# Front stage of a transformer layer: four tokens and two weight rows per partition, and one of four layernorm tiles on ScalarE

## The diff under test

Each partition takes four neighbouring tokens (4 KB in one piece of DRAM) in place of one token of each tile, in the load of x and in the store of the normalised rows, whose DRAM tensor is now in token order. Each partition takes two neighbouring rows of a projection weight (512 bytes in one piece for a head, where it was 256), and a projection is fetched in one 1 MB transfer, where it was two of 512 KB. Row k of a pair goes with column k::2 of x, so the transposes read every second column, here and in the second stage. The tokens of batch 0's transposed copy and of the logits are put back in order by strided copies on ScalarE and VectorE. The last of the four normalisations of a batch moves from VectorE to ScalarE, as Identity with a scale and a shift; VectorE makes the shift with one small instruction. ScalarE does it for batch b + 1 right after it has taken the transposes of batch b, ahead of the logits of batch b - 1.

```diff
@@ -112,33 +113,43 @@
         const_loaded, made = sem("const_loaded"), sem("made")
         stats_done, mean_done, std_done, rstd_done = sem("stats_done"), sem("mean_done"), sem("std_done"), sem("rstd_done")
         xn_done, xt_ready, xt_out = sem("xn_done"), sem("xt_ready"), sem("xt_out")
+        shift_done, last_done = sem("shift_done"), sem("last_done")
         first_hi, first_lo = sem("first_hi"), sem("first_lo")
         lg_ready, al_done, lb_ready, lg_out = sem("lg_ready"), sem("al_done"), sem("lb_ready"), sem("lg_out")
         stage_loaded = [sem(f"stage_loaded{n}") for n in range(8)]
         stage_hi, stage_used = sem("stage_hi"), sem("stage_used")
         shared_hi = sem("shared_hi")
 
-        x_src = ins["L0_attn_x"].rearrange("b (q p) d -> b p q d", p=P)
-        wq_src = ins["L0_attn_Wq"].rearrange("h (k p) d -> k p h d", p=P)
-        wk_src = ins["L0_attn_Wk"].rearrange("h (k p) d -> k p h d", p=P)
-        wv_src = ins["L0_attn_Wv"].rearrange("h (k p) d -> k p h d", p=P)
+        x_src = ins["L0_attn_x"].rearrange("b (p q) d -> b p q d", q=QT)
+        xn_to = dram["xn"].rearrange("b (p q) d -> b p q d", q=QT)
+        wq_src = ins["L0_attn_Wq"].rearrange("h (p k) d -> p h (k d)", k=KD)
+        wk_src = ins["L0_attn_Wk"].rearrange("h (p k) d -> p h (k d)", k=KD)
+        wv_src = ins["L0_attn_Wv"].rearrange("h (p k) d -> p h (k d)", k=KD)
...
         def stage_view(n):
-            return staged[:, n * H * DK:(n + 1) * H * DK].rearrange("p (h d) -> p h d", h=H)
+            return staged[:, n * KD * H * DK:(n + 1) * KD * H * DK].rearrange("p (h k d) -> p h k d", h=H, k=KD)
+
+        def in_order(tokens):
+            return tokens.rearrange("p (t q) -> p t q", q=QT)
+
+        def turned_order(tokens):
+            return tokens.rearrange("p (q t) -> p t q", q=QT)
 
         loads = []
-        for src, which in ((wq_src, 0), (wk_src, 1)):
+        for which in range(2):
             for k in range(KD):
-                loads.append((src[k], stage_view(len(loads)),
+                loads.append((which, stage_view(which)[:, :, k, :],
                               [wqk[:, :, which, hl, k, :].rearrange("p j (h d) -> p j h d", h=2) for hl in range(2)]))
         for k in range(KD):
-            loads.append((wv_src[k], stage_view(len(loads)),
+            loads.append((2, stage_view(2)[:, :, k, :],
                           [wv[:, hl, k, :].rearrange("p (h d) -> p h d", h=H) for hl in range(2)]))
-        loads.append((wo_src, wo_in[:, :, :], [wo[:, hl, :, :] for hl in range(2)]))
+        loads.append((3, wo_in[:, :, :], [wo[:, hl, :, :] for hl in range(2)]))
         HERE = len(loads) - 1
+        fetches = [(src, stage_view(n).rearrange("p h k d -> p h (k d)")) for n, src in enumerate((wq_src, wk_src, wv_src))]
+        fetches.append((wo_src, wo_in[:, :, :]))
...
@@ -149,23 +160,25 @@
                 def load_x(b):
                     if b >= DEEP:
                         sp.wait_ge(xn_done, b - DEEP + 1)
+                        sp.wait_ge(last_done, b - DEEP + 1)
                     sp.dma_start(x_in[b % DEEP][:, :, :], x_src[b]).then_inc(x_loaded[b % DEEP], DMA)
 
                 def store(b):
                     sp.wait_ge(xn_done, b + 1)
-                    sp.dma_start(dram["xn"][b], xn[b % DEEP][:, :, :]).then_inc(xn_stored[b % DEEP], DMA)
+                    sp.wait_ge(last_done, b + 1)
+                    sp.dma_start(xn_to[b], xn[b % DEEP][:, :, :]).then_inc(xn_stored[b % DEEP], DMA)
 
                 load_x(0)
                 sp.dma_start(gate_b[:, :], ins["L0_ffn_gate_b"].rearrange("(a n) -> a n", a=1).broadcast_to([P, E])
                              ).then_inc(const_loaded, DMA)
-                sp.dma_start(gate_w[:, :, :], ins["L0_ffn_gate_w"].rearrange("(k p) e -> p k e", p=P)
+                sp.dma_start(gate_w[:, :, :], ins["L0_ffn_gate_w"].rearrange("(p k) e -> p k e", k=KD)
                              ).then_inc(const_loaded, DMA)
                 for b in range(1, DEEP):
                     load_x(b)
                 for b in range(B):
                     store(b)
-                    if b < len(loads):
-                        sp.dma_start(loads[b][1], loads[b][0]).then_inc(stage_loaded[b], DMA)
+                    if b % 2 == 0 and b // 2 < len(fetches):
+                        sp.dma_start(fetches[b // 2][1], fetches[b // 2][0]).then_inc(stage_loaded[b // 2], DMA)
...
@@ -203,9 +216,14 @@
                             act.wait_ge(lg_ready, b - 1)
                         act.activation(xt[b % 2][:, k, :], xt_ps[b % 2][:, k, :], ACT.Copy).then_inc(xt_out, 1)
 
+                def normalise_last(b):
+                    act.wait_ge(shift_done, b + 1)
+                    act.activation(xn[b % DEEP][:, QT - 1, :], x_in[b % DEEP][:, QT - 1, :], ACT.Identity,
+                                   bias=shift[b % 2][:, 0:1], scale=rstd[b % 2][:, QT - 1:QT]).then_inc(last_done, 1)
+
                 def split(n):
                     view, parts = loads[n][1:]
-                    act.wait_ge(stage_loaded[n], DMA)
+                    act.wait_ge(stage_loaded[loads[n][0]], DMA)
...
@@ -213,24 +231,28 @@
                     act.wait_ge(lg_ready, b + 1)
                     if b >= 2:
                         act.wait_ge(lb_ready, b - 1)
-                    act.activation(al[b % 2][:, :], lg_ps[b % 2][0:E, :], ACT.Copy).then_inc(al_done, 1)
+                    act.activation(al[b % 2][:, :].rearrange("e (p q) -> e p q", q=QT),
+                                   lg_ps[b % 2][0:E, :].rearrange("e (q p) -> e p q", q=QT), ACT.Copy).then_inc(al_done, 1)
 
                 act.wait_ge(made, 5)
                 act.activation(keep["ident_r"][:, :], ident[:, :], ACT.Copy).then_inc(made, 1)
                 deviation(0)
+                normalise_last(0)
                 for b in range(B):
                     if b + 1 < B:
                         deviation(b + 1)
                     take_xt(b)
+                    if b + 1 < B:
+                        normalise_last(b + 1)
                     if b == 0:
                         for k in range(KD):
-                            act.activation(keep["xnt"][0][:, HI, k, :], xt_ps[0][:, k, :], ACT.Copy).then_inc(first_hi, 1)
+                            act.activation(in_order(keep["xnt"][0][:, HI, k, :]), turned_order(xt_ps[0][:, k, :]), ACT.Copy).then_inc(first_hi, 1)
                     else:
...
@@ -255,7 +277,9 @@
                         dve.wait_ge(xn_stored[b % DEEP], b // DEEP * DMA)
                         dve.wait_ge(xt_ready, (b - DEEP + 1) * KD)
                     dve.wait_ge(rstd_done, b + 1)
-                    for q in range(QT):
+                    dve.scalar_tensor_tensor(shift[b % 2][:, 0:1], mean_var[b % 2][:, QT - 1, 0:1], -1.0,
+                                             rstd[b % 2][:, QT - 1:QT], ALU.mult, ALU.mult).then_inc(shift_done, 1)
+                    for q in range(QT - 1):
                         last = dve.tensor_scalar(xn[b % DEEP][:, q, :], x_in[b % DEEP][:, q, :], mean_var[b % 2][:, q, 0:1],
                                                  rstd[b % 2][:, q:q + 1], ALU.subtract, ALU.mult)
                     last.then_inc(xn_done, 1)
...
@@ -294,14 +318,15 @@
             def _(pe):
                 def transposes(b):
                     pe.wait_ge(xn_done, b + 1)
+                    pe.wait_ge(last_done, b + 1)
                     if b >= 2:
                         pe.wait_ge(xt_out, (b - 1) * KD)
                     if b == 2:
                         pe.wait_ge(first_lo, KD)
                     for k in range(KD):
                         for q in range(QT):
-                            last = pe.transpose(xt_ps[b % 2][:, k, q * P:(q + 1) * P].bitcast(F32R),
-                                                turned[b % DEEP][:, q, k * P:(k + 1) * P], keep["ident_r"][:, :])
+                            last = pe.transpose(xt_ps[b % 2][:, k, q * P:(q + 1) * P].bitcast(F32R), turned[b % DEEP][:, q, k::KD],
+                                                keep["ident_r"][:, :])
                         last.then_inc(xt_ready, 1)
...
@@ -437,6 +462,7 @@
         acc_loaded = [sem(f"acc_loaded{r}") for r in range(2)]
         first_added, routed_added = sem("first_added"), sem("routed_added")
         x_src = ins["L0_attn_x"].rearrange("b (q p) d -> b p q d", p=P)
+        xn_rows = dram["xn"].rearrange("b (q p) d -> b p q d", p=P)
         out_d = out.rearrange("b (q p) d -> b p q d", p=P)
...
@@ -787,8 +813,7 @@
                     for k in range(KD):
                         to = take(f"n{k}", u)
                         for q in range(QT):
-                            last = pe.transpose(to[:, q * P:(q + 1) * P].bitcast(F32R), normal[:, q, k * P:(k + 1) * P],
-                                                ident[:, :])
+                            last = pe.transpose(to[:, q * P:(q + 1) * P].bitcast(F32R), normal[:, q, k::KD], ident[:, :])
...
@@ -1395,7 +1420,7 @@
```

(17 more changed lines are left out.)

## The program it belongs to

```python
xn = _layernorm(x, axis=-1)
x = x + _L0_attn_ref(xn, Wq, Wk, Wv, Wo, bo) + _L0_ffn_ref(xn, gate_w, gate_b, ...)

def _layernorm(x, axis=-1, eps=1e-05):
    m = jnp.mean(x, axis=axis, keepdims=True)
    v = jnp.var(x, axis=axis, keepdims=True)
    return (x - m) / jnp.sqrt(v + eps)
...
    router_logits = jax.nn.sigmoid(x @ gate_w + gate_b)
    expert_values, expert_indices = jax.lax.top_k(router_logits, k=TOP_K)
```

## Baseline

| | before |
|---|---|
| time, median of 3 (us) | 2010.85 |
| lowest to highest (us) | 1996.94 to 2021.26 |
| profiled execution, its own time (us) | 2014.18 |
| its span in the profile (us) | 2012.4 |
| PE / DVE / ACT / POOL busy share of the span | 95% / 70% / 61% / 50% |
| mean granted TensorE clock | 0.969 of full speed |

### One profiled run, no edit

The page is one execution under the profiler, slowest core; times in us unless marked ns, Lnnn a source line. Parts: engine busy times, 40 slices in busy tenths (PEclk is TensorE's granted clock), DMA queues, the critical chain, the costliest instruction groups (busy, mean ns, idle before and its releaser), DMA issues.

```text
span 2012.4 us, 53274 instructions
## 1 busy us (share of the span) xinstructions
PE 1908.8 (95%) x20422; PEld 1727.5 (86%) x20422; DVE 1405.3 (70%) x4092; ACT 1232.9 (61%) x3354; POOL 1010.3 (50%) x1506
## 2 busy tenths in 40 slices
PE   5899999999999999999999999999999999999988
PEld 2488888888888898999999999999988888888877
DVE  7678876666666666667666667666666777777775
ACT  4555665666666666666666666666664655555554
POOL 0243456676766643343443433433445666666662
PEclk9989999999999998999999999999998999989999
DMA  9544322434343304545445445455321322323210
GB/s 271 189 158 169 125 65 95 132 103 142 109 132 98 125 26 151 159 158 189 153 146 181 156 151 177 156 176 164 116 69 54 111 85 80 97 69 95 59 55 21
DMA packets 158602, 249.91 MB, mean 124 GB/s; under 512 B 27280, under 2 KB 112528, under 8 KB 158352
## 3 DMA queue, kind: packets, MB, share of 16 engines
q1 hardware_dynamic: 134688, 150.79, 23.0%
q0 software_dynamic: 23664, 95.70, 14.6%
HBM read 151.54 MB, written 94.90 MB: 122 GB/s over the span
## 4 chain that ended last, share of the span: by engine, by line
PE 70%; POOL 10%; DVE 7%; issue 4%; ACT 2%; another core or an unknown queue 2%; DMA 0%; POOLq 0%; DVEq 0%; SPq 0%
PE d_bank L695 13%; PE d_bank L733 12%; PE d_bank L747 10%; PE d_bank L722 9%; POOL d_probs L1346 8%; PE d_bank L763 6%; PE d_bank L708 6%; PE d_bank L821 6%; DVE d_probs L1017 5%; PE d_bank L808 3%; PE d_bank L779 2%; ACT d_probs L890 1%; PE d_bank L831 1%; PE d_bank L768 1%
## 5 line engine op out<-in xcount | busy, mean ns | idle before, releaser
L1346 POOL TENSOR_SCALAR d_probs<-d_probs,d_inverse 128x512 f32<-128x512 f32 (+3 forms) x1024 | 560.9, 563 | 812.2 <-DVE d_inverse L1023 811.2
L890 ACT ACTIVATE d_probs<-d_probs,d_bias 128x512 f32<-128x512 f32 (+3 forms) x1024 | 562.7, 552 | 145.0 <-DVE d_bias L1017 139.4
L1017 DVE CUSTOM_DVE_ANT_0 d_probs<-d_bank,mask 128x512 f32<-128x512 f32 (+3 forms) x1024 | 435.0, 486 | 65.3 <-remote 46.5
L695 PE MATMUL d_bank<-d_xnt,wqk_all 128*128 128x512 f32 x1536 | 417.9, 408 | 21.1 <-issue 14.7
L695 PEld LDWEIGHTS d_bank<-d_xnt,wqk_all 128*128 128x128 f32 x1536 | 277.5, 193 | 76.6 <-issue 17.4
L733 PE MATMUL d_bank<-d_ks,d_qs 64*128 64x512 f32 (+3 forms) x3072 | 308.3, 348 | 11.8 <-issue 8.4
L747 PE MATMUL d_bank<-d_probs_t,d_v 128*64 128x128 f32 x5120 | 309.0, 276 | 0.0
L733 PEld LDWEIGHTS d_bank<-d_ks,d_qs 64*128 64x128 f32 x3072 | 272.6, 205 | 30.8 <-issue 11.8
L747 PEld LDWEIGHTS d_bank<-d_probs_t,d_v 128*64 128x64 f32 x5120 | 278.1, 137 | 17.1 <-issue 5.4
L883 ACT ACTIVATE d_probs_t<-d_bank 128x512 f32<-128x512 f32 (+1 forms) x384 | 189.4, 525 | 159.2 <-PE d_bank L722 107.6
L722 PEld LDWEIGHTS d_bank<-ident_r,d_probs_moved 64*128 64x128 f32 x5120 | 227.5, 136 | 63.8 <-issue 63.4
(11 more groups left out here) (126 smaller groups left out, 2208.2 us busy)
## 6 DMA issues: line engine op xcount, KB each, us to landing
queued_rows<-d_zeros SPq DMA_DIRECT2D x79, 256.0 KB, 2.4
d_x<-queued_rows SPq DMA_DIRECT2D x79, 256.0 KB, 3.1
routed_rows<-d_y SPq DMA_DIRECT2D x79, 256.0 KB
expert_rows<-d_w SPq DMA_DIRECT2D x32, 384.0 KB
a_x_in<-in_L_attn_x SPq DMA_DIRECT2D x16, 512.0 KB, 8.0
xn_rows<-a_xn SPq DMA_DIRECT2D x16, 512.0 KB, 4.9
d_normal<-xn_rows SPq DMA_DIRECT2D x32, 256.0 KB
d_base<-in_L_attn_x SPq DMA_DIRECT2D x32, 256.0 KB
```

What stands on the lines that cost most here:

```text
L695: last = pe.matmul(to[:, :], wqk[:, n % PAIRS, "qk".index(kind), wa, k, :], xnt[n // PAIRS % 2][:, xb, k, :], start=first, stop=(k == KD - ...
L890: act.activation(part, part, ACT.Exp, bias=bias[:, i, h:h + 1], scale=-1.0, accum_out=total[which][:, at % 4:at % 4 + 1]).then_inc(exp_don ...
L1017: dve.tensor_tensor_reduce(out=probs[:, i, h, 0:cols], in0=bank(f"s{fill}", u, h)[:, at * P:at * P + cols], in1=mask[:, T - cols:T], scale ...
L1346: pool.tensor_scalar(part, part, inverse[which][:, at % 4:at % 4 + 1], 1.0, ALU.mult, ALU.mult).then_inc(norm_done, 1)
```

## Expected

The prediction took full DMA engines to bound the front from 20 to 60 us and TensorE its late batches; 6 to 10 us plus 1 or 2 gave 7 to 12 us less, taken as 9: 2002 us, range 1984 to 2017.

## On the chip

The edit cost 0.6% of the run time.

| | before | after |
|---|---|---|
| time, median of 42 runs each (us) | 2010.55 | 2024.69 |
| lowest to highest (us) | 1994.92 to 2033.98 | 2005.59 to 2043.8 |
| ratio, 95% interval | 1 | 1.006 (1.0041 to 1.0079) |
| profiled execution: time, span (us) | 2014.18, 2012.4 | 2008.59, 2006.8 |
| its mean granted TensorE clock | 0.969 | 0.979 |

The changed kernel is 0.6% slower, 8 to 16 us by the interval. Ratios here leave disturbed executions out, while medians take in all. The profiled execution of the changed kernel (2008.59 us) is one of its quickest, with a higher granted clock than that of before (0.979 against 0.969), so its span can't be set against the other's; the durations of single instructions can.

A forecast was written before the change was run, and what follows sets the result against it.

The forecast's parts named there:

- the strided read: Transposes, mostly second stage: reading rows at a stride; even at twice their 252 ns, far cheaper than 41 us of table loads.
- the crowded 40 us: Front, 20 to 60 us, DMA engines full: lighter transfers let six batches save 1 to 1.8 us each, 6 to 10 us.
- ScalarE "has room": Front: ScalarE takes 16 more tiles of about 0.4 us, 6.4 us, and is busy for half of each window.
- The late batches: Front, 60 to 80 us: VectorE loses 4 us net, of which only 1 or 2 count, since TensorE ends these batches.
- The rival named: Front: Identity and root may not share ScalarE's table; 41 us of loads, some 25 showing: 2036 us; over 1% slower: 0.05.

## Afterwards

### Why the prediction was wrong

The forecast was 9 us less, in a range of 1984 to 2017 us; it came out 14 us more, at 2024.69.

**The main cause is the stride in the second stage's transposes.** The change gives each partition two neighbouring weight rows, so the transposes must take every second column of x, also in the second stage, where TensorE is busy for about 95% of the time. A transpose loads its input as weights: 128 straight columns took 140 ns, every second of 256 takes 197 ns. A block of eight transposes grew from 0.72 to 1.17 us, and 15 such blocks make 6.8 us. With the changed kernel's second stage put back to straight columns alone, the kernel took 2040.65 us (ratio 1.0002 to the kernel before, 0.9966 to 1.0039) beside 2040.84 us for the kernel before and 2052.17 us for the changed one (ratio 1.0052, 1.0003 to 1.0101), on the same chip. With only that stride added to the kernel before it took 2056.22 us beside 2043.83 (ratio 1.0098, 1.0057 to 1.0138). The smaller pieces in which the second stage reads the normalised rows back are no rival: they were still in the kernel that took 2040.65 us.

- **The first step that failed: the strided read was named and left out of the sum.** The prediction said that the second stage changes little since its transposes are few, and that a slow strided read "would cost far less" than a rival of which it let 25 us show. There are 120, and 57 ns on each, on the engine that bounds the stage, are 6.8 us: as much as the lower end of the expected gain. The Trainium skill ("TensorE: Matmul & The Clock Gate", section "LDWEIGHTS (loading the stationary operand)") gives a weight load as the number of columns over 1.2, by which 128 columns would take some 107 ns, an estimate. The traces do not agree: the same 128 columns take 140 or 197 ns, by their spacing. The Trainium skill's page "SBUF — State Buffer" (section "Door 1: The DMA port swizzle") holds that up to four fp32 elements of stride are free. The trace does not agree for these loads: a stride of two costs 57 ns more, and the measurement decides.

- **The second step that failed: 6 to 10 us expected from the crowded 40 us, nothing gained.** The prediction said that DMA spaced six batches about 6 us apart, and that with lighter transfers they would follow VectorE's work, 4.5 us a batch. The transfers did get lighter. The same 12.6 MB took 91.4% of the DMA engines' time where it took 105.7%, in 5,021 packets where it took 17,081. (The Trainium skill's page "DMA: Bandwidth & Descriptors", section "Why small descriptors are slow (HBM only)", has small pieces pay a fixed overhead each. The fall agrees.) The 6 us were read from the two longest steps, 6.5 and 6.1 us; the other four were 5.2 to 5.4. VectorE's own work was some 4.7 us of each, and over the six steps it waited 4.3 us for x and 1.2 us for ScalarE's high parts of the weights. In the changed kernel it waited 6.0 us for the high parts in place of both, so batch 10 began at 52.5 to 52.9 us in three executions where it had begun at 52.3 to 53.1 in four. ScalarE's tile waits for VectorE's shift; the weight split stands behind that tile in ScalarE's order; VectorE's split waits for it, and VectorE's next moments and next shift stand behind that. One turn is 5.40 us, five times in a row. With straight columns and the split moved ahead of the tile, into ScalarE's idle 2.2 us, the six batches took 27.1 us, the predicted 4.5 us each, and the second stage began at 76.54 us, where with the change's order it began at 82.92 us. So the work of VectorE was priced well, and what failed was the wait: the gain was there, and ScalarE's order took it. Neither the lighter transfers alone nor the new order alone was run on the kernel before, so how the gain divides between them is open.

- **ScalarE "has room": true in busy time, false in order.** It was busy for about half of each window before. The prediction added up 16 tiles of 0.4 us (they took 0.60) and didn't ask what stands behind them in ScalarE's own queue.

- **The late batches: 1 or 2 us expected, nothing gained.** The prediction had TensorE end them. Before the change VectorE did: it had no idle time there, and TensorE waited 0.3 to 0.6 us a batch for its rows; the step was 3.44 us. VectorE did get faster (with straight columns the step was 3.2 us), but in the changed kernel eight strided transposes took 1.33 us where they had taken 0.88, TensorE became the slower engine, and the step was 3.48 us.

- **The rival named was wrong.** Identity brought no table load between batches: ScalarE loaded two tables in the whole front, both at its start. In the kernel before it had loaded two there as well, where the prediction counted one.

In sum, the second stage began on average 1.6 us later (84.81, 84.53, 82.96 and 82.78 us in four executions with the front unchanged, 85.55, 85.22 and 85.31 in three with it changed), where it was expected 7 to 12 us sooner, and within it the blocks of transposes took TensorE 6.8 us more. That is 8.4 us, the lower end of the measured 8 to 16. What remains is open: the kernel before with the stride alone lost 12 us by its medians, nearly twice what its weight loads add up to, while five transposes for one, which cost TensorE 33 us more strided than straight, lost 8.5 us by medians and, in two profiled executions at the same granted clock, 17.9. That the stride costs time is shown; its size beyond the 6.8 us is not. The direction was missed by the front and the stride together: without the stride in the second stage the kernel was still not the 9 us faster that was forecast, but as fast as before.

### What to carry to other kernels

When a layout change moves a stride from a transfer to an engine, count the instructions that now read it on the engine that bounds each stage: 120 weight loads, each 57 ns longer, cost 6.8 us here, where the better transfers had brought the front's end no sooner. When work moves to an engine with idle time, write down its queue in order and follow who waits for what stands behind the new item; a step that repeated to a hundredth of a microsecond was such a loop here. One execution is not enough for a microsecond: the end of one and the same front differed by 2 us between executions. If the idle time is a wait, fill it with something that needs nothing from the engine waited for.

### What the runs showed of the hardware

- A transpose's weight load of 128 fp32r columns: 140 ns straight, 197 ns at a stride of two elements. In the second stage both durations hardly vary (137 to 143, and 194 to 202), in every kernel run. Other weight loads of 128 columns in the same kernel took 188 to 193 ns without this stride, so the 57 ns are measured for transposes alone.
- The time follows the mean granted TensorE clock closely. Among the executions of the changed kernel one took 2007.85 us at 0.981 and another 2042.19 us at 0.963, about 19 us for each hundredth; a straight line through all 44 gives the same. It fits that the changed kernel's profiled span (2006.8 us at 0.979) was below that of the kernel before (2012.4 us at 0.969) though it is the slower kernel.
- A 128 x 256 fp32 tile with a scale and a shift for each partition took ScalarE 598 ns; the tile that VectorE normalises, of the same size, took 407 ns.
